# The mask of the local scores from one engine in all four slots, and the sine product of the projection left in PSUM

### What is the reference?

```python
x = x + 0.5 * ffn(layernorm(x), ...)       # "ffn": two layers of local attention and a gated MLP
x = x + attn(layernorm(x), Wq, Wk, Wv, Wo) # 16 heads of width 8, rotary positions, causal, 1024 tokens
x = x + 0.5 * ffn(layernorm(x), ...)       # the same two layers again
# x: 4 batches x 1024 tokens x 128
def _layer(x, ...):                        # one layer of ffn
    q, k, v = split(shift_token(x) @ wqkv)             # 8 heads of width 64
    q, k = rotary_xpos(l2norm(q) * qs, l2norm(k) * ksc)
    sim = einsum(q * 8, k)                             # window of 64, looking one window back
    sim = where(mask, -max, sim)
    x = x + (softmax(sim) @ v) @ wo
    h = layernorm_plain(shift_token(x)) * lg + lb
    a, g = split(h @ w1 + b1)
    return x + (a * gelu(g)) @ w2 + b2
```

### Which lines change?

ScalarE writes the mask into the score banks for slots 0 and 1 too, and TensorE's mask matmuls go; a tiny matmul stays ahead of the scores in every slot. To open the banks, TensorE writes them once ahead of each ffn pass. The copy of the first batch's values moves from ScalarE to VectorE. VectorE's reciprocal stands right behind its sum in every slot, and in slot 3 TensorE turns both halves of the probabilities behind the scores, where the first half stood ahead of them. In the projection of the global attention VectorE multiplies by the sine in place in PSUM and adds the two products (GpSimd did the addition), ScalarE copies the projected values (VectorE did), and GpSimd does the last subtraction (VectorE did).

```diff
 # TensorE, local attention
+            def open_scores(k):
+                pe.wait_ge(n_out, 1 + (2 * k + 1) * BLOCKS)
+                for i in range(2):
+                    last = pe.matmul(ps_s[:, i, :], identb[:], mask[:, 1:2, :].broadcast_to([P, PAIRS, P]), start=True, stop=True)
+                last.then_inc(opened, 1)
...
-                    if s >= SEEDED:
-                        need(pe, seed_done, *tile, s - SEEDED + 1)
-                        need(pe, qkt_sb, *tile, 2 * b + 2)
-                        pe.matmul(ps_s[:, 0, 0:2], identb[:], nothing[:], start=False, stop=False, skip_group_check=True)
-                    else:
-                        need(pe, exp_done, *tile, b)
-                        for i in range(2):
-                            if i == 1:
-                                need(pe, qkt_sb, *tile, 2 * b + 2)
-                            pe.matmul(ps_s[:, i, :], identb[:], band(tile[1]).broadcast_to([P, PAIRS, P]),
-                                      start=True, stop=False, skip_group_check=True)
+                    need(pe, seed_done, *tile, b + 1)
+                    need(pe, qkt_sb, *tile, 2 * b + 2)
+                    pe.matmul(ps_s[:, 0, 0:2], identb[:], nothing[:], start=False, stop=False, skip_group_check=True)
...
-                    if s == 3:
-                        turn_probs(s, (0,))
                     scores(s)
                     if s == 1:
                         linear(1)
-                    turn_probs(s, (1,) if s == 3 else (0, 1))
+                    turn_probs(s)
...
 # VectorE, local attention
                 for s in range(B):
-                    if s == 1:
+                    if s < 2:
                         keep_values(s)
                     if s != 2:
                         sum_exponentials(s)
-                    if s == 1:
                         reciprocals(s)
                     if s == 3:
                         attention_out()
...
                         squares(s)
                     if s == 2:
                         sum_exponentials(s)
-                    if s != 1:
                         reciprocals(s)
...
 # ScalarE, local attention
+                def seed_last():
+                    act.wait_ge(opened, tile0[0] // DEPTH + 1)
+                    need(act, exp_done, *tile0, B - 1)
+                    act.activation(ps_s[:].rearrange("p a (u k) -> p (a u) k", k=P),
+                                   band(tile0[1]).broadcast_to([P, UNITS, P]), ACT.Copy).then_inc(seed_done.sem, 1)
...
                     squares(s)
                     if s == 2:
                         seed_scores(2)
+                    if s >= 2:
+                        keep_values(s)
                     if s != 1:
-                        keep_values(s)
                         keep_outputs(s)
...
                     exponentials(s)
+                    if s == 0:
+                        seed_scores(1)
                     if s == 2:
                         seed_scores(3)
+                    if s == 3 and tile0 is not None:
+                        seed_last()
...
 # projection of the global attention: TensorE, VectorE, ScalarE, GpSimd
-                upto(pe, grot, 2 * n)
+                upto(pe, gsum, n - 1)
                 for j in range(2):
-                    last = pe.matmul(ps_s[:, j, :], gw_s[:, 2 + j, :], z, start=True, stop=True)
+                    last = pe.matmul(turned_bank(n)[:, j, :], gw_s[:, 2 + j, :], z, start=True, stop=True)
...
             for n in range(2 * B + 1):
                 if n < 2 * B:
-                    rotated(n, t1, ps_qk, gcos, 0)
+                    times_cosine(n)
                 if n > 0:
...
+                    residual(n - 1)
                 if n < 2 * B:
-                    rotated(n, t2, ps_s, gsin, 1)
...
-                if n < 2 * B:
-                    keep_projected_values(n)
+                    times_sine(n)
+                    turned_sum(n)
...
+                    act.wait_ge(gv_ps, n + 1)
+                    act.activation(v_all[:, b * S:(b + 1) * S].rearrange("p (h t d) -> p t h d", h=GH, t=NT)[:, 4 * u:4 * u + 4, :, :],
+                                   psr[:, u, :].rearrange("p (t h d) -> p t h d", t=4, d=GD), ACT.Copy).then_inc(gv_sb, 1)
...
-                pool.wait_ge(grot, 2 * n + 2)
-                pool.tensor_tensor(t1[:, n % 2, :], t1[:, n % 2, :], t2[:, n % 2, :], ALU.add).then_inc(gsum, 1)
+                pool.wait_ge(gr1, n + 1)
+                pool.wait_ge(gp2, n + 1)
+                pool.tensor_tensor(parts[n % 4][:, :, 2, :], resid[n % 2], parts[n % 4][:, :, 1, :], ALU.subtract).then_inc(gp3, 1)
```

More of the change, by code:

```diff
@@ L146, in program, with turned_bank @@
                            o_all[:, 0:3 * CW], o_all[:, 3 * CW:6 * CW])]
+        def turned_bank(n):
+            return (ps_s[:], psr[:, 2:4, :])[n % 2]
         resid = [t.rearrange("p (a t) -> p a t", a=2) for t in (sqk[:], o_all[:, 6 * CW:8 * CW])]
@@ L201, in program @@
         v_sb = [one(f"v_sb{b}", 1) for b in range(B)]
-        seed_done = one("seed_done", 2)
+        seed_done = one("seed_done", 4)
         s_ps = one("s_ps", 4)
@@ L231, in program @@
         memsets = sem("memsets")
+        opened = sem("opened")
         ident_in = sem("ident_in")
@@ L257, in program @@
         gv_sb = sem("gv_sb")
-        grot = sem("grot")
+        gcosd = sem("gcosd")
+        gsind = sem("gsind")
         gsum = sem("gsum")
@@ L295, in program @@
         credits = {
-            "vector": [v_sb[1], hs_ready, ss_red, qkn_done, t1_done, rot_done, max_done,
+            "vector": [v_sb[0], v_sb[1], hs_ready, ss_red, qkn_done, t1_done, rot_done, max_done,
                        esum_done, rsum_done, y1_done, hn_done, glu_done, yo_done],
-            "scalar": [rn_log, rn_done, sq_done, qkt_sb, pt_sb, o2_sb, v_sb[0], v_sb[2], v_sb[3], exp_done, seed_done, hq_done, lnv_done, rstd_done,
+            "scalar": [rn_log, rn_done, sq_done, qkt_sb, pt_sb, o2_sb, v_sb[2], v_sb[3], exp_done, seed_done, hq_done, lnv_done, rstd_done,
                        gelu_done],
@@ L476, in exp_slot_free @@
                     eng.wait_ge({"wt": w_tsb, "wm": w_done}[kind], 2 * g + k + 1)
-        SEEDED = 2
         JOBS = [("v", 0), ("o2", 0), ("qkt", 0), ("qkt", 1), ("g", 0), ("g", 1), ("pt", 0), ("pt", 1), ("g", 2),
@@ L906, in _ @@
             pe.wait_ge(memsets, N_MEMSET)
+            open_scores(0)
             steps(pe, step, 0)
@@ L915, in _ @@
                 z = y_in[:, n // 2, 1 + n % 2 * CW:1 + (n % 2 + 1) * CW]
-                upto(pe, grot, 2 * n - 1)
+                upto(pe, gcosd, n)
                 for j in range(2):
@@ L930, in _ @@
             pe.wait_ge(gv_sb, 2 * B)
-            pe.wait_ge(grot, 4 * B)
+            pe.wait_ge(gsum, 2 * B)
             def max_job(g, k):
@@ L1029, in _ @@
             norm(2, xf, EVEN_FIRST, 0)
+            open_scores(1)
             steps(pe, step, DEPTH)
@@ L1256, in _, with table, times_cosine @@
             v3 = lambda t, u: t[:, u, :].rearrange("p (a t) -> p a t", a=2)
-            def rotated(n, dst, src, tab, part):
-                dve.wait_ge(gqk_ps, 2 * n + part + 1)
+            def table(tab, n):
+                return tab[:, n % 2 * CW:(n % 2 + 1) * CW].unsqueeze(1).broadcast_to([P, 2, CW])
+            def times_cosine(n):
+                dve.wait_ge(gqk_ps, 2 * n + 1)
                 upto(dve, gp1, n - 1)
-                dve.tensor_tensor(v3(dst, n % 2), src[:], tab[:, n % 2 * CW:(n % 2 + 1) * CW].unsqueeze(1).broadcast_to([P, 2, CW]),
-                                  ALU.mult).then_inc(grot, 1)
@@ L1265, in keep_projected_values @@
[L1265 to L1271, removed]
+                upto(dve, gr1, n - 1)
+                dve.tensor_tensor(v3(t1, n % 2), ps_qk[:], table(gcos, n), ALU.mult).then_inc(gcosd, 1)
@@ new lines, in times_sine, with turned_sum, residual @@
+            def times_sine(n):
+                dve.wait_ge(gqk_ps, 2 * n + 2)
+                dve.tensor_tensor(turned_bank(n), turned_bank(n), table(gsin, n), ALU.mult).then_inc(gsind, 1)
+            def turned_sum(n):
+                dve.wait_ge(gcosd, n + 1)
+                dve.wait_ge(gsind, n + 1)
+                dve.tensor_tensor(v3(t1, n % 2), turned_bank(n), v3(t1, n % 2), ALU.add).then_inc(gsum, 1)
+            def residual(n):
+                dve.wait_ge(gp1, n + 1)
+                dve.wait_ge(gsum, n + 1)
+                upto(dve, gp3, n - 1)
+                dve.tensor_tensor(resid[n % 2], v3(t1, n % 2), parts[n % 4][:, :, 0, :], ALU.subtract).then_inc(gr1, 1)
@@ L1283, in _ @@
[L1283 to L1286, removed]
-                if n < 2 * B:
-                    keep_projected_values(n)
+                    times_sine(n)
+                    turned_sum(n)
             dve.wait_ge(gv_sb, 2 * B)
             dve.wait_ge(gp3, 2 * B)
-            dve.wait_ge(grot, 4 * B)
+            dve.wait_ge(gsum, 2 * B)
@@ L1483, in seed_scores @@
                         return
```

(5 more changed lines are left out.)

### Where does the old version spend its time?

The page is one execution under the profiler, slowest core; times in us unless marked ns, Lnnn a source line. Parts: engine busy times, 40 slices in busy tenths (PEclk is TensorE's granted clock), DMA queues, the critical chain, the costliest instruction groups (busy, mean ns, idle before and its releaser), DMA issues.

```text
span 2211.8 us, 46094 instructions
## 1 busy us (share of the span) xinstructions
PE 2033.4 (92%) x16760; PEld 1071.1 (48%) x16760; DVE 1624.8 (73%) x1854; ACT 1510.0 (68%) x3226; POOL 905.9 (41%) x864
## 2 busy tenths in 40 slices
PE   7899999999999776999999999878999999999997
PEld 3555555555555332343434334235555555555553
DVE  4888888888888367666676666347888888888884
ACT  4787778778777441665666666657877787787773
POOL 3666656656665131000000000017666666566651
PEclk9999999999999895999999999899999999999998
DMA  4111111111111123011101010011111111111111
GB/s 136 27 25 24 24 24 45 31 35 24 24 24 25 34 79 102 23 35 33 41 27 45 23 44 24 1 36 28 25 24 24 24 46 30 34 24 24 24 25 46
DMA packets 56876, 76.91 MB, mean 35 GB/s; under 512 B 9389, under 2 KB 28673, under 8 KB 56741
## 3 DMA queue, kind: packets, MB, share of 16 engines
q1 hardware_dynamic: 56741, 75.10, 12.8%
HBM read 31.50 MB, written 9.10 MB: 18 GB/s over the span
## 4 chain that ended last, share of the span: by engine, by line
PE 54%; issue 15%; ACT 14%; DVE 10%; POOL 5%; DVEq 0%; DMA 0%; ACTq 0%; POOLq 0%; SPq 0%
PE ps L984 7%; PE psr L947 6%; PE ps L968 6%; ACT pr L1475 6%; PE ps L766 5%; PE psr L809 4%; PE psr L826 4%; PE psr L780 4%; PE ps L716 3%; DVE t L1132 3%; PE psr L816 2%; POOL t L1649 2%; ACT L1533 2%; PE psr L796 2%; POOL pr L1630 2%
## 5 line engine op out<-in xcount | busy, mean ns | idle before, releaser
L1303 DVE TENSOR_REDUCE nm<-psr 128x1 f32<-128x640 f32 (+6 forms) x352 | 353.0, 1027 | 141.4 <-PE psr L948 140.1
L1630 POOL TENSOR_TENSOR pr<-pr,psum_e 128x512 f32<-128x512 f32 x256 | 260.7, 1039 | 317.8 <-DVE psum_e L1100 317.6
L1643 POOL TENSOR_TENSOR t<-qkn,rope_n 128x512 f32<-128x512 f32 x256 | 333.6, 1324 | 84.8 <-DVE qkn L1122 84.5
L1475 ACT ACTIVATE pr<-ps,nmax 128x128 f32<-128x128 f32 x1024 | 277.5, 386 | 18.9 <-DVE nmax L1150 18.3
L1649 POOL TENSOR_TENSOR t<-t 128x512 f32<-128x512 f32 x128 | 204.5, 1597 | 157.4 <-DVE t L1132 155.6
L1463 ACT ACTIVATE prT<-psr 128x512 f32<-128x512 f32 x256 | 143.1, 597 | 182.6 <-PE psr L780 182.6
L1566 ACT ACTIVATE y_in<-ps 128x512 f32<-128x512 f32 x308 | 177.6, 597 | 130.3 <-PE ps L971 109.5
L716 PE MATMUL ps<-wqkv_s,hs 128*128 128x512 f32 x512 | 249.7, 611 | 15.5 <-DVE qkn L1122 6.8
L1566 ACT ACTIVATE t<-ps 128x512 f32<-128x512 f32 (+2 forms) x290 | 144.9, 530 | 114.7 <-PE ps L971 79.5
L1666 POOL COPY gel<-y_att 128x256 f32<-128x256 f32 x16 | 6.3, 400 | 528.3 <-PE ps L984 528.2
L1150 DVE TENSOR_REDUCE nmax<-ps 128x8 f32<-128x1024 f32 x128 | 156.4, 1222 | 87.2 <-PE ps L766 87.2
(11 more groups left out here) (186 smaller groups left out, 4130.2 us busy)
## 6 DMA issues: line engine op xcount, KB each, us to landing
vprev<-vown SPq DMA_DIRECT2D x260, 128.0 KB, 2.2
prT<-scratch_q SPq DMA_DIRECT2D x24, 144.0 KB
pr<-scratch_k SPq DMA_DIRECT2D x24, 144.0 KB
wqkv_s<-wqkv SPq DMA_DIRECT2D x4, 768.0 KB, 4.5
qkn<-scratch_q SPq DMA_DIRECT2D x20, 144.0 KB
vown<-scratch_k SPq DMA_DIRECT2D x20, 144.0 KB
oT<-scratch_q SPq DMA_DIRECT2D x20, 144.0 KB
qT<-scratch_k SPq DMA_DIRECT2D x20, 144.0 KB
```

The source lines that it names most:

```text
L1303: dve.tensor_reduce(nm[:, g % 2, heads[0]:heads[0] + len(heads), t], where[:, :, 0:(t + 1) * P] if 2 <= t < 4 else flat, axis=AX, op=ALU.m ...
L1475: last = act.activation(pr[:, u, j, :], ps_s[:, j // 4, (j % 4) * P:(j % 4 + 1) * P], ACT.Exp, bias=nmax[:, u, j:j + 1])
L1630: pool.tensor_tensor(half, half, psum_e[:, b % 2, 1, 4 * h:4 * h + 4].unsqueeze(2).broadcast_to([P, 4, P]), ALU.mult).then_inc(p_norm.sem, 1)
L1643: pool.tensor_tensor(dst, src, tab, ALU.mult).then_inc(t2_done.sem, 1)
```

### What were the times without the change?

| what | value |
|---|---|
| time, median of 3 runs | 2209.67 us |
| profiled execution: own time, span | 2213.67 us, 2211.8 us |
| PE (TensorE) busy | 2033.4 us (92%) |
| DVE (VectorE) busy | 1624.8 us (73%) |
| ACT (ScalarE) busy | 1510.0 us (68%) |
| POOL (GpSimd) busy | 905.9 us (41%) |
| chain that ended last, by engine | PE 54%, issue 15%, ACT 14%, DVE 10%, POOL 5% |
| granted TensorE clock, mean | 0.966 of full speed |

### Faster or slower?

The kernel now needs 2.5% more time.

The kernel takes 2267.61 us after the change (median of four runs, 2264.62 to 2270.00) against 2210.62 us before it (four runs, 2209.65 to 2214.26). The ratio is 1.0254, with a 95% interval of 1.024 to 1.0267: 57 us slower. The profiled executions differ by 51 us (2264.62 and 2213.67).

The account below looks back on a forecast made before the run. The prediction took different engines to bound a step in turn, ScalarE from slot 3's exponentials to slot 1's values. Steps cost 42 to 54 us, the projection gives 15, net 27 to 39 slower: 2242 us, range 2200 to 2272.

Parts of the forecast that it names:

- That ScalarE, not TensorE, sets the pace from the end of slot 3 to slot 1: Local attention step: from slot 3's exponentials to slot 1's values ScalarE runs without a gap and is the limit.
- The sum for a step, 0.55 us in slot 0, 0.75 in slot 1 and 0.4 in slot 3, together 1.7: Local attention: time added per step by mask copies and later transposes, about 1.7 us.
- That slot 0 is a copy of 1.0 us less the 0.47 us of the values' copy: Slot 0: a mask copy of about 1.0 us on ScalarE, 0.47 given back by the values' copy; about 0.55 longer.
- That some of it hides, so that only 1.3 to 1.7 us a step count: Local steps: of about 1.7 us, 1.3 estimated if some hides; 32 full steps cost 42 to 54 us.
- Transposes behind the scores in slot 3: Slot 3: four transposes, 0.66 us, leave a wait for the keys; ScalarE waits for the variance behind them; about 0.4 added.
- The earlier reciprocals buy nothing: Local attention: the earlier reciprocal on VectorE gains nothing, since nothing then waits for GpSimd.
- The projection gives 15 us: Global attention's projection: a chunk goes from 6.90 us to about 4.9 to 5.1; eight chunks give 15 us.
- The strongest way to the other side: TensorE the limit throughout: its 1.0 us a step counts in full, 32 us; with the projection 2163 us; faster: chance 0.2.

### Why was the prediction right on the direction and short on the size?

The main cause is the two mask copies that ScalarE took over, 1.03 us each in every step of the local attention (a step has four slots, one for each batch): with the masks of slots 0 and 1 written by TensorE again and all else as changed, the kernel took 2211.5 us against 2267.6, so 56 us hang on them. With the copies cut to 16 columns (0.19 us) and every wait kept, it took 2217.5 us.

**That ScalarE, not TensorE, sets the pace from the end of slot 3 to slot 1: right.** The copies stand between the exponentials and the squares. Behind the squares wait the sum of squares with the norms, and the keys that the scores need, for which TensorE stood idle 2.01 us in slot 1 where it had waited 0.39. That TensorE is busy for 19 us less does not show in the time.

**The sum for a step, 0.55 us in slot 0, 0.75 in slot 1 and 0.4 in slot 3, together 1.7: close, and short in slot 3.** A step went from 43.03 to 44.83 us. From one start of ScalarE's exponentials to the next, slots 0, 1 and 3 got 0.53, 0.71 and 0.55 us longer; from one start of TensorE's projection to the next it is 0.27, 0.97 and 0.54. Slot 2, where TensorE runs back to back, did not change.

**That slot 0 is a copy of 1.0 us less the 0.47 us of the values' copy: right in the total, not shown term by term.** With the masks of slots 0 and 1 by TensorE again, slot 0 by the exponentials took 10.84 us against 11.03 before the change, so there the values' copy, with the earlier reciprocal, gave back 0.19 us and not 0.47: ScalarE then waited 0.33 us for VectorE's sum of squares. The mask copies added 0.72 us in slot 0 and 0.71 in slot 1 to that kernel. That both terms of slot 0 were some 0.3 us too large and cancel is luck, if they can be taken apart this way.

**That some of it hides, so that only 1.3 to 1.7 us a step count: this step failed.** Nothing hid: the common step got 1.80 us longer, more than the whole sum, and the local steps of the two traces together 62.5 us, where 32 steps of 1.7 would be 54. This shading took up to 13 us out of the forecast (0.4 us in 32 steps).

**What the sum had no term for: TensorE's clock.** Six steps of the two passes ran with a mean granted clock of 0.96 and were some 1.16 us longer than the others, 7 us in all. In each of the six the clock fell within 2 us behind the wait of 2.01 us for the keys in slot 1. With the masks put back (a wait of 0.64 us) or the copies cut short (1.22 us) no step but the first of a pass fell below 1.00 in the one trace of each kernel, so these 7 us go with the copies as a second cost. The first full step of the second pass was 42.20 us at a clock of 0.92, where it had been 37.89 at 1.00; with the masks put back it was still 41.61 at 0.96, and with the transposes ahead as well 38.09 at 1.00, so this one does not hang on the copies alone.

**Transposes behind the scores in slot 3: right, and mis-sized.** The forecast was 0.4 us a step. With the first half put ahead of the scores again the kernel took 2246.0 us, 21.6 less than the change; in the common step that is 0.49 us, and two of the six steps with the lower clock were gone.

**The earlier reciprocals buy nothing: not refuted, and not shown.** With both masks and transposes as before, and the reciprocals and the values' copy as changed, a step took 42.97 us where it had been 43.03. No run separates the two.

**The projection gives 15 us: too much.** Alone it took the kernel from 2211.1 to 2200.3 us, a gain of 10.7 (6 to 14 by the interval). The chunk went from 6.91 to 4.82 us, close to the forecast of 4.9 to 5.1. But the stage, up to the first scores of the global attention, went from 55.9 to 43.5 us, 12.4 less; in the seventh of the eight chunks ScalarE waited 1.67 us longer for a store of an older chunk than in the chunk before, which the forecast had no term for. In the trace of the projection alone the stage took 41.7 us, with the first four matmuls at 1.96 us where they had taken 2.76. The medians show less than the traces, within the spread of the runs.

The strongest way to the other side, TensorE as the limit throughout with 2163 us, did not come about: TensorE's busy time fell by 0.73 us in a common step, not the 1.0 of the forecast, and TensorE then stood idle for ScalarE.

By medians, with the transposes counted ahead of the masks: 2211.1 before; 10.7 less by the projection; 5.1 less with the values' copy and the reciprocals (not clear of the spread); 16.2 more by the transposes; 56.1 more by the masks: 2267.6. The spans of the two profiled executions differ by 50.4 us, the medians by 57: the profiled execution before lies 3.1 us above its median and the one after 3.0 us below, so most of the rest is the spread of the runs, and no trace places it.

### What carries over to other kernels?

Work taken off the engine with the highest busy share gains nothing where that engine waits for another one, and costs time where the other engine sets the pace (here 0.7 us a step for each copy of 1.03); look in the timeline for the engine that runs without a gap in that stretch. Before a filler is moved behind other work, see whether it stood in a wait: there it was free. If a sum by slots has been worked out from the chain, do not cut it because something might hide.

### What did the runs show of the hardware?

Behind one and the same wait TensorE's clock fell in some steps and not in others. The timeline of TensorE in slot 1 of a step with the lower clock, and of the next step without it:

```profile
270.26 0.18 PE L766 MATMUL ps<-nothing,identb 128*128 128x2 bf16 x1 [2.01 <-ACT kT L1461]
270.37 1.10 PE L770 MATMUL ps<-kT,qT 64*64 64x128 f32 x32
271.40 1.94 PE L820 MATMUL psr<-hn,w_s 128*128 128x512 f32 x2
273.13 1.91 PE L784 MATMUL psr<-identf,pr 128*128 128x128 f32 x8
```

```profile
316.25 0.18 PE L766 MATMUL ps<-nothing,identb 128*128 128x2 bf16 x1 [2.01 <-ACT kT L1461]
316.35 1.10 PE L770 MATMUL ps<-kT,qT 64*64 64x128 f32 x32
317.39 1.12 PE L820 MATMUL psr<-hn,w_s 128*128 128x512 f32 x2
```

After the same wait of 2.01 us the same work takes 1.94 us in one step and 1.12 in the other. The stretch with the lower clock:

```profile
271.40:274.20 2.80, 2.80 (x11) 1.66 (x8) 2.80 (x3) 0.00 (x0) 1.56 (x2) 0.53 0.00 0
```

A granted clock of 0.53 is nearly all at the lower of the two levels, 1.2 GHz of 2.4. "TensorE: Matmul & The Clock Gate" of the Trainium skill, Part 1: The HAM clock gate, states that this gate lets either half or all of the clock's pulses through, 1.2 or 2.4 GHz. This stretch agrees, if a little of it ran at the full rate. In all six steps with the lower clock the fall came behind this wait; why one step falls and the next does not is not shown by these runs.
